# Weight loads in quarters, layer-norm tiles taken up at other slots, and first loads and products in another order, in an attention-plus-FFN block on eight cores

## The chip, the cores and the metric

The kernel runs on the 8 cores of one Trainium2 chip. Four sequences of 2048 tokens are split in pairs of cores: core `2b + p` computes the output rows `p, p+2, ...` of sequence `b` (its "own" 1024 tokens) and needs the keys and values of the other 1024 tokens too. No data passes between cores. The metric is the device time in microseconds (us) of the slowest core.

## The reference

```python
xn = layernorm(x)                                   # x: 4 x 2048 x 2048, f32
q = (xn @ Wq) as 16 heads of 128;  k = xn @ Wk;  v = xn @ Wv     # one k/v head
attn = softmax(causal(q k^T / sqrt(128)))
y = x + concat_heads(attn @ v) @ Wo + bo
y = y + (silu(xn @ w_gate^T) * (xn @ w_up^T)) @ w_down^T         # hidden 8192
```

## The kernel before

**The stream of TensorE.** The work is a list of "slots" and "backs" (`phases`, L45). A slot is 16 matmuls of 128x512 into one of four PSUM banks (`ring`): one gate, up or query tile (`group`, L452). A back is 32 tiles of 4 matmuls: the down projection of 512 hidden units (`down`), or the output projection of four heads (`wo`). Slots 0 to 15 are the gate and up tiles of the first 512 hidden units, for the own tokens 0 to 511 (tiles 0 to 3, slots 0 to 7) and 512 to 1023 (tiles 4 to 7, slots 8 to 15). Then follow `down` 0, 16 slots, `down` 1, 8 query slots, 16 slots, `down` 2, and so on, to `down` 15. A `wo` splits the 16 slots around it in 8 and 8. Slot numbers leave the backs out.

**Layer norm.** An x tile is 128 tokens by 2048. For each: `moments` on VectorE (L665: four bn_stats L668, one aggregation, an addition), `rstd` on GpSimd (L333), `shift` on VectorE (L675), `normalise` on ScalarE (L557, the pass L561 writes `xn_nat`, two buffers in `probs`), `transposes` on TensorE (L381, 8 + 8 into `turn` and `avps`), and `xnt_out`, a copy by VectorE (L679) and one by ScalarE (L564) out of PSUM. The next tile's transposes need those copies. `part` (L433) is a group over some of the tokens, for slot 0, so that it can start with two tiles.

**The other core's tiles** are numbers 8 to 15. `OTH_AT` (L37) puts the transposes of tile 8 + i before slot 16 + 2i, and its `keys_values` (L401, 32 small matmuls) right behind that slot's group; `keys_values` waits for both copies of the tile. `own_keys_values` (L417) does the same for the own tokens. `NORM_AFTER` (L40) says after which slot `moments`, `rstd`, `shift` and `normalise` of a tile stand in the programs of VectorE, GpSimd and ScalarE.

```python
        for j in range(...):             # ScalarE, L650 to L662, in short
                    if i:
                        after_slot(j - 1)        # tanh or query copy, kv_out, normalise(NORM_AFTER[j - 1])
                    if j in OTH_AT:
                        xnt_out(OTH_AT[j])
```

VectorE's loop (L790 to L803) has the same order: `after_slot(j - 1)` with moments and shift, then `xnt_out`. Each engine runs its program strictly in order.

**Attention.** From slot 40 on each slot begins with the scores of one piece of one head (`scores`, up to 1024 keys, one sub-unit), whose row maximum (VectorE), exponential (ScalarE, L611) and scaling follow. SyncE then transposes the probabilities by a DMA (L303, `probsT<-probs`), and four slots after a pair of heads is complete TensorE multiplies them with the values (`attend`, L479, `avps`). Two heads go together over 8 query tiles `tk` with 256 (tk + 1) keys, so sub-units grow to 1024 keys, in a cycle of 24 slots. The probabilities have five buffers; ScalarE waits (L607) until the one it overwrites has been transposed.

**Loads.** GpSimd issues all weight loads (f32 in HBM, bf16 in SBUF) in one in-order program, each behind a count of finished tiles `p_ring`. `load_chunk` (L320) loads one gate, up or query tile of 512 KB into a ring of eight, as soon as the one it replaces is used up. `load_back` (L326) loads the 2048 KB of a `down` or `wo` into the one buffer `wd_sb`, as soon as the back before it is done. SyncE issues the x loads, in the first stretch behind `d_gu`, the landings of chunks (L290), and at the end the output, one DMA of 1024 KB for each token tile (L307).

Of the kernel before, what the change touches and what calls it, by code (L numbers as in the profile page):

```python
# [36 lines left out]
OTH_AT = {16 + 2 * i: NT + i for i in range(NT)}  # L37
OWN_KV_AT = {11: 0, 13: 1}

NORM_AFTER = {13: NT, **{16 + 2 * i: NT + 1 + i for i in range(NT - 1)}}  # L40

# [108 lines left out]
def build_nc():  # L150
# [16 lines left out]
    with contextlib.ExitStack() as ctx:  # L167
# [119 lines left out]
        def sync_program(E):  # L287
            for t in range(NT):
                if t >= 4:
                    E.wait_ge(d_gu[t - 2], 16)  # L290
                E.dma_start(out=x_tile(t), in_=x_own_d[t * 128:(t + 1) * 128, :]).then_inc(d_own[t], 16)
            E.wait_ge(d_wkv, 16)
            for t in range(NT, 2 * NT):
                if t >= NT + 2:
                    E.wait_ge(a_xn, t - 1)
                E.dma_start(out=x_tile(t), in_=x_oth_d[(t - NT) * 128:(t - NT + 1) * 128, :]).then_inc(d_oth[t % 2], 16)
            for sub in C.subs:
                E.wait_ge(v_scale, sub.n + 1)
                if sub.pair >= 2:
                    E.wait_ge(p_av, sub.pair - 1)  # L300
                n = sub.cols // 128
                j0 = sub.key0 // 128
                E.dma_start_transpose(out=pair_T(sub.pair)[:, j0:j0 + n, sub.hh, :],  # L303
                                      in_=prob(sub)).then_inc(d_pt[sub.n % N_PROB], 16)
            E.wait_ge(p_av, len(C.pair_of))
            E.dma_start(out=bo_sb, in_=bo_d).then_inc(d_bo, 16)
            for tt in range(NT):  # L307
                E.wait_ge(v_ring, C.freed[C.k_tile["down", 15, tt, 3]][1])
                E.dma_start(out=y_d[tt * 128:(tt + 1) * 128, :],
                            in_=y_sb[:, tt * 2048:(tt + 1) * 2048]).then_inc(d_out, 16)  # L310
            E.wait_ge(d_out, 16 * NT)

        def gpsimd_program(E):
# [11 lines left out]

            def load_back(n):  # L326
                if n:
                    kind, what = C.back[n - 1]
                    E.wait_ge(p_ring, C.k_tile[kind, what, 7, 3] + 1)
                kind, what = C.back[n]  # L330
                E.dma_start(out=wd_sb[:, :], in_=(wd_d if kind == "down" else wo_d)[what]).then_inc(d_wd, 16)

# [16 lines left out]
            load_chunk(5)  # L349
            rstd(4)  # L350
            load_chunk(6)
            rstd(5)
            load_chunk(7)
            rstd(6)
            E.dma_start(out=wkv_sb, in_=wkv_d).then_inc(d_wkv, 16)
            rstd(7)
            load_back(0)


            events = [(C.chunk_end[n - N_CHUNK], 0, n) for n in range(N_CHUNK, len(C.chunk))]  # L360
            for n in range(1, len(C.back)):
                kind, what = C.back[n - 1]
                events.append((C.k_tile[kind, what, 7, 3] + 1, 1, n))
            for j, t in NORM_AFTER.items():
                events.append((C.k_slot[j] + 1, 2, t))
            for _, which, n in sorted(events):
                if which == 0:
                    load_chunk(n)
                elif which == 1:
                    load_back(n)  # L370
                else:
                    rstd(n)

        def tensor_program(E):
# [123 lines left out]
            def back(kind, what):  # L498
                n = C.back.index((kind, what))
                E.wait_ge(d_wd, 16 * (n + 1))  # L500
                if kind == "wo":
# [28 lines left out]
            part(0, 2, 4)  # L530
            group(1)
            group(2)
            transposes(4)
            group(3)
            transposes(5)
            group(4)
            group(5)
            transposes(6)
            group(6)
            transposes(7)  # L540
            group(7)
# [14 lines left out]
        def scalar_program(E):  # L556
# [84 lines left out]
            xnt_out(7)  # L641

            def after_slot(j):
# [5 lines left out]

            j = 8  # L650
            for n in [8] + [len(what) for kind, what in C.phases[2:] if kind == "slots"]:
                for i in range(n):
# [11 lines left out]
        def vector_program(E):  # L664
# [104 lines left out]
            xnt_out(3)  # L769
            after_group(0)  # L770
            after_group(1)
            moments(4)
            shift(4)
            after_group(2)
            xnt_out(4)
            after_group(3)
            moments(5)
            shift(5)
            xnt_out(5)
            after_group(4)  # L780
            after_group(5)
            moments(6)
# [3 lines left out]
            shift(7)  # L786
            after_group(6)
            xnt_out(7)
            after_group(7)
            j = 8  # L790
            for kind, what in [("slots", range(8))] + C.phases[1:]:
                if kind != "slots":
# [92 lines left out]
```

## Time and profile before

| | us |
|---|---|
| median of 3 runs | 1837.31 (1836.93 to 1980.49) |
| the profiled execution | 1841.43 |
| its span, core 5, the slowest | 1839.8 |
| the spans of the eight cores | 1811.7 to 1839.8 |
| TensorE busy, of 1839.8 | 1747.7 (95%) |
| VectorE, ScalarE busy | 1028.4, 371.0 |

The span runs from the first to the last instruction; 1.6 us of the execution lie around it. A matmul of 512 columns is shown with some 380 ns, but the next starts 216 ns after it: matmuls overlap, so what a group takes is read from where the next one starts.

### The profile page before, as it was taken

Reading aid. Unit: us, or ns where it says so; the run is one execution under the profiler, and the core shown is the slowest. Engines: PE = TensorE matmul, PEld = TensorE weight load, DVE = VectorE, ACT = ScalarE, POOL = GpSimd, SP = SyncE. Lnnn points to the kernel's source line nnn. Section 1 sums busy time; section 2 is a strip of 40 time slices with the busy share of each in tenths; the row PEclk is TensorE's granted clock in tenths of the full one; section 3 lists DMA queues with packets and bytes.
Section 4 is the critical chain, followed back from the end, with each engine's and each line's share of the span. In section 5 each row is a group of like instructions: output and inputs, shape, how many; then the busy total and the mean of one; then the engine's idle time right before and its main releaser. Section 6 shows DMA issues by size and latency. Waiting matters only on the chain.

```text
span 1839.8 us, 25627 instructions; the slowest of 8 cores (1811.7 to 1839.8 us)
## 1 busy us (share of the span) xinstructions
PE 1747.7 (95%) x8752; PEld 839.3 (46%) x8752; DVE 1028.4 (56%) x1864; ACT 371.0 (20%) x726; POOL 96.9 (5%) x186
## 2 busy tenths in 40 slices
PE   4599789997999999999999999999889999999998
PEld 2354454443444444444444444444444444444443
DVE  4326333574655666646676665576665745545625
ACT  3311320312223122133111313312203120000000
POOL 1010000000000000000000000000000000000000
PEclk8899889998999999999999999999999999999999
DMA  9484434649657475476546756636748473454224
GB/s 231 105 158 92 103 69 73 101 71 112 98 101 114 73 124 91 83 120 112 95 71 96 124 86 115 115 60 121 95 54 130 72 153 52 74 92 92 46 46 183
DMA packets 181372, 184.22 MB, mean 100 GB/s; under 512 B 156800, under 2 KB 156928, under 8 KB 175360
## 3 DMA queue, kind: packets, MB, share of 16 engines
q0 software_dynamic: 23760, 118.50, 38.3%
q1 hardware_dynamic: 157200, 63.99, 18.6%
q8 instruction: 75, 1.23, 0.3%
q14 instruction: 49, 0.40, 0.1%
q10 hardware_dynamic: 288, 0.10, 0.0%
HBM read 254.90 MB, written 8.39 MB: 143 GB/s over the span
## 4 chain that ended last, share of the span: by engine, by line
PE 90%; DVE 3%; ACT 2%; DMA 2%; issue 1%; POOL 0%; SPq 0%; DVEq 0%; ACTq 0%; POOLq 0%
PE ring L460 50%; PE ring L511 30%; PE avps L488 4%; PE score L475 3%; DMA probsT<-probs 2%; DVE ln_st L668 2%; ACT probs L561 2%; PE turn L390 1%; PE avps L390 1%; ACT probs L611 0%; DVE stats L712 0%; PE score L428 0%; PE score L421 0%; POOL ln_st L335 0%; PE ring L445 0%
## 5 line engine op out<-in xcount | busy, mean ns | idle before, releaser
L460 PE MATMUL ring<-xnT,gu_ring 128*128 128x512 bf16 x4592 | 1041.0, 383 | 0.0
L460 PEld LDWEIGHTS ring<-xnT,gu_ring 128*128 128x128 bf16 x4592 | 452.8, 99 | 530.4 <-issue 19.5
L746 DVE TENSOR_TENSOR y_sb<-y_sb,ring 128x512 f32<-128x512 f32 x640 | 436.2, 688 | 100.3 <-PE ring L511 98.8
L511 PE MATMUL ring<-wd_sb,hact 128*128 128x512 bf16 x2048 | 444.8, 379 | 0.6 <-DVE y_sb L746 0.6
L511 PEld LDWEIGHTS ring<-wd_sb,hact 128*128 128x128 bf16 x2048 | 200.2, 98 | 242.6 <-issue 1.1
L611 ACT ACTIVATE probs<-score,stats 128x1024 bf16<-128x1024 f32 (+2 forms) x192 | 171.8, 895 | 635.6 <-DVE stats L709 626.1
L709 DVE TENSOR_REDUCE stats<-score 128x1 f32<-128x1024 f32 (+3 forms) x128 | 131.1, 1024 | 123.8 <-PE score L475 117.2
L693 DVE SCALAR_TENSOR_TENSOR gated<-gated,ring 128x512 f32<-128x512 f32 x128 | 87.4, 683 | 151.4 <-ACT gated L592 151.4
L706 DVE TENSOR_TENSOR score<-score,mask_sb 128x256 f32<-128x256 f32 x128 | 55.4, 433 | 208.5 <-PE score L475 208.5
L697 DVE SCALAR_TENSOR_TENSOR hact<-gated,ring 128x512 bf16<-128x512 f32 x128 | 87.6, 684 | 141.6 <-PE ring L460 141.0
L592 ACT ACTIVATE gated<-ring 128x512 f32<-128x512 f32 x128 | 76.3, 596 | 396.6 <-PE ring L460 392.8
L511 PE MATMUL ring<-wd_sb,qaT 128*128 128x512 bf16 x512 | 111.2, 379 | 0.0
L475 PE MATMUL score<-kT,qaT 128*128 128x512 bf16 (+1 forms) x320 | 93.6, 358 | 9.1 <-ACT probs L611 9.1
L488 PE MATMUL avps<-probsT,v_sb 128*128 128x256 bf16 x576 | 76.2, 279 | 15.1 <-DMA probsT<-probs 15.1
L511 PEld LDWEIGHTS ring<-wd_sb,qaT 128*128 128x128 bf16 x512 | 50.1, 98 | 60.4
L488 PEld LDWEIGHTS avps<-probsT,v_sb 128*128 128x128 bf16 x576 | 57.2, 100 | 33.9 <-issue 19.5
L390 PE MATMUL turn<-id_sb,probs 128*128 128x128 bf16 x128 | 12.7, 259 | 59.9 <-ACT probs L561 59.9
L323 POOL DMA_DIRECT2D gu_ring<-wu_l x64 | 33.9, 530 | 463.4 <-PE ring L460 463.4
L712 DVE TENSOR_REDUCE stats<-score 128x1 f32<-128x256 f32 (+3 forms) x64 | 52.8, 825 | 6.6
L323 POOL DMA_DIRECT2D gu_ring<-wg_l x64 | 34.2, 535 | 405.8 <-PE ring L460 405.3
L475 PEld LDWEIGHTS score<-kT,qaT 128*128 128x128 bf16 x320 | 29.6, 97 | 51.2 <-issue 19.6
L610 ACT ACTIVATE stats<-stats 128x1 f32<-128x1 f32 x64 | 18.9, 295 | 136.8 <-DVE stats L714 129.0
(52 smaller groups left out, 483.3 us busy)
## 6 DMA issues: line engine op xcount, KB each, us to landing
gu_ring<-wg_l POOLq DMA_DIRECT2D x64, 512.0 KB, 6.3
gu_ring<-wu_l POOLq DMA_DIRECT2D x64, 512.0 KB, 5.7
wd_sb<-wd_l POOLq DMA_DIRECT2D x16, 2048.0 KB, 13.9
y_sb<-x_own SPq DMA_DIRECT2D x8, 1024.0 KB, 12.5
probsT<-x_oth SPq DMA_DIRECT2D x8, 1024.0 KB, 7.6
gu_ring<-wq_l POOLq DMA_DIRECT2D x16, 512.0 KB, 5.8
wd_sb<-wo_l POOLq DMA_DIRECT2D x4, 2048.0 KB, 14.2
y<-y_sb SPq DMA_DIRECT2D x8, 1024.0 KB, 3.9
```

Source lines behind the costliest of these rows:

```text
L323: E.dma_start(out=gu_ring[:, n % N_CHUNK * 2048:(n % N_CHUNK + 1) * 2048], in_=chunk_src[n]).then_inc(d_gu[n % N_CHUNK], 16)
L460: mm = E.matmul(out, w[:, dc * 128:(dc + 1) * 128], xnT[:, dc * 1024 + th * 512: dc * 1024 + (th + 1) * 512], start=(dc == 0), stop=(dc == ...
L475: mm = E.matmul(score2[:, lo:hi], qa(sub.head, sub.tk), kT[:, sub.key0 + lo: sub.key0 + hi], start=True, stop=True)
L488: mm = E.matmul(avps[:, 0:256], v_sb[:, jt * 128:(jt + 1) * 128], pair_T(pair)[:, jt, :, :], start=(jt == 0), stop=(jt == n - 1))
L511: mm = E.matmul(out, lhs, wd_sb[:, i * 2048 + es * 512: i * 2048 + (es + 1) * 512], start=(i == 0), stop=(i == 3))
L592: E.activation(gated[:, (n - 1) % 2 * 512:((n - 1) % 2 + 1) * 512], ring[k % N_RING], AF.Tanh, scale=0.5).then_inc(a_tanh, 1)
L611: E.activation(prob(sub), score2[:, 0:sub.cols], AF.Exp, bias=negm(sub), accum_out=zsum(sub)).then_inc(a_exp, 1)
L693: E.scalar_tensor_tensor(buf, buf, 1.0, ring[k % N_RING], ALU.add, ALU.mult).then_inc(v_ring, 1)
L697: E.scalar_tensor_tensor(hact[:, hq * 1024 + th * 512: hq * 1024 + (th + 1) * 512], buf, 0.5, ring[k % N_RING], ALU.mult, ALU.mult).then_i ...
L706: E.tensor_add(diagonal, diagonal, mask_sb[:, :]).then_inc(v_mask, 1)
L709: E.reduce_max(negm(sub), score2[:, 0:sub.cols], axis=AX.X, negate=True).then_inc(v_max, 1)
L746: E.tensor_add(ysl, ysl, ring[k % N_RING]).then_inc(v_ring, 1)
```

## The change

Four things are changed.

1. `load_back` loads a quarter (512 KB, one of the four 128-row blocks of the weight) at a time. The first quarter goes as before when the back ahead is done; quarter i waits for i fifths of the slots between the two backs: slots 0, 3, 6, 9 of 16, slots 0, 1, 3, 4 of 8, slots 0, 4, 9, 14 of 24. The back waits for all four.
2. `NORM_AFTER`: tiles 9 to 15 are normalised after slots 15, 17, ..., 27 instead of 16, 18, ..., 28; tile 8 after slot 13 as before. The own keys and values move from slots 11 and 13 to 13 and 15.
3. The first stretch: all eight chunks are issued before the second four own tiles are normalised, the x loads wait for other chunks, TensorE does slots 0 to 7 nearly whole before it needs tiles 6 and 7, and slots 8 to 11 are done in two halves of 256 tokens each.
4. The last token tile of the output goes out in four pieces of 256 KB, each when its columns are ready.

```diff
-OWN_KV_AT = {11: 0, 13: 1}
-NORM_AFTER = {13: NT, **{16 + 2 * i: NT + 1 + i for i in range(NT - 1)}}
+OWN_KV_AT = {13: 0, 15: 1}
+NORM_AFTER = {13 + 2 * i: NT + i for i in range(NT)}
...
             for t in range(NT):
                 if t >= 4:
-                    E.wait_ge(d_gu[t - 2], 16)
+                    E.wait_ge(d_gu[3 + (t - 4) // 2 * 2], 16)
...
-                E.wait_ge(v_ring, C.freed[C.k_tile["down", 15, tt, 3]][1])
-                E.dma_start(out=y_d[tt * 128:(tt + 1) * 128, :],
-                            in_=y_sb[:, tt * 2048:(tt + 1) * 2048]).then_inc(d_out, 16)
+                for es in range(4):
+                    if tt < NT - 1 and es < 3:
+                        continue
+                    E.wait_ge(v_ring, C.freed[C.k_tile["down", 15, tt, es]][1])
+                    lo = 0 if tt < NT - 1 else es * 512
+                    E.dma_start(out=y_d[tt * 128:(tt + 1) * 128, lo:(es + 1) * 512],
+                                in_=y_sb[:, tt * 2048 + lo:tt * 2048 + (es + 1) * 512]).then_inc(d_out, 16)
...
+            def back_key(n, i):
+                k0 = C.k_tile[(*C.back[n - 1], 7, 3)] + 1
+                k1 = C.k_tile[(*C.back[n], 0, 0)]
+                return k0 + i * (k1 - k0) // 5
...
-                kind, what = C.back[n - 1]
-                events.append((C.k_tile[kind, what, 7, 3] + 1, 1, n))
+                events += [(back_key(n, i), 1, (n, i)) for i in range(4)]
...
-            group(1)
-            group(2)
+            for j in range(1, 6):
+                group(j)
             transposes(4)
-            group(3)
+            group(6)
             transposes(5)
-            group(4)
-            group(5)
+            group(7)
+            part(8, 4, 6)
+            part(9, 4, 6)
             transposes(6)
-            group(6)
+            part(10, 4, 6)
+            part(11, 4, 6)
             transposes(7)
-            group(7)
-            E.wait_ge(v_xnt, NT)
-            E.wait_ge(a_xnt, NT)
-            for j in range(8, 16):
+            for j in range(8, 12):
+                part(j, 6, 8)
+            for j in range(12, 16):
                 slot(j)
...
             xnt_out(3)
             after_group(0)
+            after_group(2)
             normalise(4)
-            after_group(2)
+            after_group(4)
+            normalise(5)
             xnt_out(4)
-            normalise(5)
+            after_group(6)
             xnt_out(5)
-            after_group(4)
             normalise(6)
             xnt_out(6)
             normalise(7)
-            after_group(6)
             xnt_out(7)
+            after_group(8)
+            after_group(10)
```

On VectorE the moments of tile 4 stand behind group 2, those of 5 behind group 4, those of 6 and 7 behind group 7 (before: behind groups 1, 3, 5 and tile 6's copy).

TensorE in the first stretch, from group 1 to the first own keys, before (L390 is a transpose, L445 a piece of 256 tokens, L460 a group):

```order
L460 MATMUL ring<-xnT,gu_ring 128x512 x32
L390 MATMUL turn<-id_sb,probs 128x128 x8
L390 MATMUL avps<-id_sb,probs 128x128 x8
L460 MATMUL ring<-xnT,gu_ring 128x512 x16
L390 MATMUL turn<-id_sb,probs 128x128 x8
L390 MATMUL avps<-id_sb,probs 128x128 x8
L460 MATMUL ring<-xnT,gu_ring 128x512 x32
L390 MATMUL turn<-id_sb,probs 128x128 x8
L390 MATMUL avps<-id_sb,probs 128x128 x8
L460 MATMUL ring<-xnT,gu_ring 128x512 x16
```

The same place after (L399 transposes, L454 pieces, L469 groups):

```order
L469 MATMUL ring<-xnT,gu_ring 128x512 x80
L399 MATMUL turn<-id_sb,probs 128x128 x8
L399 MATMUL avps<-id_sb,probs 128x128 x8
L469 MATMUL ring<-xnT,gu_ring 128x512 x16
L399 MATMUL turn<-id_sb,probs 128x128 x8
L399 MATMUL avps<-id_sb,probs 128x128 x8
L469 MATMUL ring<-xnT,gu_ring 128x512 x16
L454 MATMUL ring<-xnT,gu_ring 128x256 x32
L399 MATMUL turn<-id_sb,probs 128x128 x8
L399 MATMUL avps<-id_sb,probs 128x128 x8
L454 MATMUL ring<-xnT,gu_ring 128x256 x32
```

Five groups instead of two now stand before tile 4's transposes, and tiles 6 and 7 have two pieces of 256 tokens before them.

ScalarE around the first two of the other core's tiles that are transposed after `down` 0 and slot 17, before (L561 normalises, L566 copies a transposed tile, L592 is tanh, L573 and L575 store keys and values):

```order
L566 COPY qaT<-avps 128x1024
L592 ACTIVATE gated<-ring 128x512
L573 CAST kT<-score 128x128
L575 CAST v_sb<-score 128x128
L561 ACTIVATE probs<-probsT,ln_st 128x2048
L592 ACTIVATE gated<-ring 128x512
L566 COPY qaT<-avps 128x1024
L573 CAST kT<-score 128x128
L575 CAST v_sb<-score 128x128
```

The same place after (L571, L576, L602, L583, L585 in the same roles):

```order
L576 COPY qaT<-avps 128x1024
L602 ACTIVATE gated<-ring 128x512
L583 CAST kT<-score 128x128
L585 CAST v_sb<-score 128x128
L602 ACTIVATE gated<-ring 128x512
L571 ACTIVATE probs<-probsT,ln_st 128x2048
L576 COPY qaT<-avps 128x1024
L583 CAST kT<-score 128x128
L585 CAST v_sb<-score 128x128
```

The normalising pass stood two instructions ahead of the copy of tile 9, and is tile 9's own; it now stands right ahead of that copy and is tile 10's.

GpSimd's loads from the end of `wo` 2 to `down` 10, before:

```order
L331 DMA wd_sb<-wd_l 128x8192
L323 DMA gu_ring<-wg_l 128x2048
L323 DMA gu_ring<-wu_l 128x2048
L323 DMA gu_ring<-wg_l 128x2048
L323 DMA gu_ring<-wu_l 128x2048
```

The same place after:

```order
L335 DMA wd_sb<-wd_l 128x2048 x2
L327 DMA gu_ring<-wg_l 128x2048
L335 DMA wd_sb<-wd_l 128x2048
L327 DMA gu_ring<-wu_l 128x2048
L335 DMA wd_sb<-wd_l 128x2048
L327 DMA gu_ring<-wg_l 128x2048
L327 DMA gu_ring<-wu_l 128x2048
```

One load of four quarters became four loads with chunks between them.

## Rows read from the trace of the kernel before

**Rows 1.** The page: the chain that ended last, shares of the span by engine.
```profile
PE 90%; DVE 3%; ACT 2%; DMA 2%; issue 1%; POOL 0%; SPq 0%; DVEq 0%; ACTq 0%; POOLq 0%
```

**Rows 2.** Cores: span and mean granted TensorE clock.
```profile
core 0: 1811.7 us, clock 0.988
...
core 5: 1839.8 us, clock 0.980
```

**Rows 3.** Waits, core 5: engine, line, releaser, us in total, times, longest.
```profile
PE turn L390 <- ACT probs L561: 59.9, 14, 14.4
...
PE avps L488 <- DMA probsT<-probs: 15.1, 2, 8.6
...
PE score L475 <- ACT probs L611: 9.1, 11, 3.1
```

**Rows 4.** Timeline of TensorE, core 5, first stretch: start, us, instructions, idle before.
```profile
36.68 8.26 PE L460 MATMUL ring<-xnT,gu_ring 128*128 128x512 bf16 x32
48.89 0.65 PE L390 MATMUL turn<-id_sb,probs 128*128 128x128 bf16 x8 [3.95 <-ACT probs L561]
...
79.73 1.01 PE L390 MATMUL turn<-id_sb,probs 128*128 128x128 bf16 x8 [7.41 <-ACT probs L561]
...
88.09 0.61 PE L390 MATMUL turn<-id_sb,probs 128*128 128x128 bf16 x8 [2.05 <-ACT probs L561]
...
88.98 17.43 PE L460 MATMUL ring<-xnT,gu_ring 128*128 128x512 bf16 x80
```

**Rows 5.** Timeline of TensorE, core 5, the other core's tiles 8, 9 and 10.
```profile
161.74 0.61 PE L390 MATMUL turn<-id_sb,probs 128*128 128x128 bf16 x8
...
162.63 3.62 PE L460 MATMUL ring<-xnT,gu_ring 128*128 128x512 bf16 x16
...
174.33 0.61 PE L390 MATMUL turn<-id_sb,probs 128*128 128x128 bf16 x8 [2.84 <-ACT probs L561]
...
175.22 5.30 PE L460 MATMUL ring<-xnT,gu_ring 128*128 128x512 bf16 x16
...
187.93 0.61 PE L390 MATMUL turn<-id_sb,probs 128*128 128x128 bf16 x8 [2.17 <-ACT probs L561]
```

**Rows 6.** Windows, core 5: TensorE busy, granted clock, DMA share, GB/s.
```profile
176.00:177.00 1.00, 1.00 (x4) 0.50 1.14 156
```

**Rows 7.** Timeline of ScalarE, core 5: a copy in the first stretch, a normalising pass later.
```profile
32.15 1.01 ACT L566 COPY xnT<-avps 128x1024 bf16<-128x1024 bf16 x1 [2.21 <-PE avps L390]
...
171.98 2.09 ACT L561 ACTIVATE probs<-probsT,ln_st 128x2048 bf16<-128x2048 f32 x1 [3.59 <-DVE ln_st L677]
```

**Rows 8.** The chain in order of time: start, us; the end of tile 15's slot.
```profile
263.88 0.89 PE score L408 x16
...
269.12 27.63 PE ring L511 x128
```

**Rows 9.** Timeline of TensorE, core 5: a long wait in attention, and an undisturbed product.
```profile
454.90 3.14 PE L488 MATMUL avps<-probsT,v_sb 128*128 128x256 bf16 x14 [8.57 <-DMA probsT<-probs]
...
1495.62 1.69 PE L488 MATMUL avps<-probsT,v_sb 128*128 128x256 bf16 x14
```

**Rows 10.** The page's DMA issues: count, KB each, median us to landing.
```profile
wd_sb<-wd_l POOLq DMA_DIRECT2D x16, 2048.0 KB, 13.9
...
y<-y_sb SPq DMA_DIRECT2D x8, 1024.0 KB, 3.9
```

**Rows 11.** Landings of probability transposes: core 0 in 1290 to 1326, core 5 in 1305 to 1332.
```profile
DMA to landing us min/median/max: 4.1/4.8/11.0
...
DMA to landing us min/median/max: 11.0/15.1/18.3
```

**Rows 12.** Landings of weight chunks: core 0 in 1290 to 1326, core 5 in 1305 to 1332.
```profile
DMA to landing us min/median/max: 5.3/6.6/11.6
...
DMA to landing us min/median/max: 12.6/14.0/14.8
```

**Rows 13.** Timeline of SyncE, core 5: the last output DMA.
```profile
1835.67 0.33 SPq L309 DMA_DIRECT2D y<-y_sb  x1
```

More of the change, by code:

```diff
@@ L307, in sync_program @@
             for tt in range(NT):
-                E.wait_ge(v_ring, C.freed[C.k_tile["down", 15, tt, 3]][1])
-                E.dma_start(out=y_d[tt * 128:(tt + 1) * 128, :],
-                            in_=y_sb[:, tt * 2048:(tt + 1) * 2048]).then_inc(d_out, 16)
-            E.wait_ge(d_out, 16 * NT)
+                for es in range(4):
[5 more added lines that the diff above has]
+                                in_=y_sb[:, tt * 2048 + lo:tt * 2048 + (es + 1) * 512]).then_inc(d_out, 16)
+            E.wait_ge(d_out, 16 * (NT + 3))
         def gpsimd_program(E):
@@ L324, in load_chunk, with load_back @@
                             in_=chunk_src[n]).then_inc(d_gu[n % N_CHUNK], 16)
-            def load_back(n):
+            def load_back(n, i):
                 if n:
-                    kind, what = C.back[n - 1]
-                    E.wait_ge(p_ring, C.k_tile[kind, what, 7, 3] + 1)
+                    E.wait_ge(p_ring, back_key(n, i))
                 kind, what = C.back[n]
-                E.dma_start(out=wd_sb[:, :], in_=(wd_d if kind == "down" else wo_d)[what]).then_inc(d_wd, 16)
+                E.dma_start(out=wd_sb[:, i * 2048:(i + 1) * 2048],
+                            in_=(wd_d if kind == "down" else wo_d)[what][:, i * 2048:(i + 1) * 2048]).then_inc(d_wd, 16)
+            def back_key(n, i):
+                k0 = C.k_tile[(*C.back[n - 1], 7, 3)] + 1
+                k1 = C.k_tile[(*C.back[n], 0, 0)]
+                return k0 + i * (k1 - k0) // 5
             def rstd(t):
@@ L349, in gpsimd_program @@
             load_chunk(5)
-            rstd(4)
             load_chunk(6)
-            rstd(5)
             load_chunk(7)
-            rstd(6)
+            for t in range(4, 8):
+                rstd(t)
             E.dma_start(out=wkv_sb, in_=wkv_d).then_inc(d_wkv, 16)
-            rstd(7)
-            load_back(0)
+            for i in range(4):
+                load_back(0, i)
             events = [(C.chunk_end[n - N_CHUNK], 0, n) for n in range(N_CHUNK, len(C.chunk))]
             for n in range(1, len(C.back)):
-                kind, what = C.back[n - 1]
-                events.append((C.k_tile[kind, what, 7, 3] + 1, 1, n))
+                events += [(back_key(n, i), 1, (n, i)) for i in range(4)]
             for j, t in NORM_AFTER.items():
@@ L369, in gpsimd_program @@
                 elif which == 1:
-                    load_back(n)
+                    load_back(*n)
                 else:
@@ L499, in back @@
                 n = C.back.index((kind, what))
-                E.wait_ge(d_wd, 16 * (n + 1))
+                E.wait_ge(d_wd, 64 * (n + 1))
                 if kind == "wo":
@@ L648, in after_slot @@
                     normalise(NORM_AFTER[j])
-            j = 8
-            for n in [8] + [len(what) for kind, what in C.phases[2:] if kind == "slots"]:
+            j = 12
+            for n in [4] + [len(what) for kind, what in C.phases[2:] if kind == "slots"]:
                 for i in range(n):
@@ L769, in vector_program @@
             xnt_out(3)
-            after_group(0)
-            after_group(1)
+            for j in range(3):
+                after_group(j)
             moments(4)
             shift(4)
-            after_group(2)
-            xnt_out(4)
             after_group(3)
+            after_group(4)
             moments(5)
             shift(5)
+            after_group(5)
+            xnt_out(4)
+            after_group(6)
             xnt_out(5)
-            after_group(4)
-            after_group(5)
+            after_group(7)
             moments(6)
@@ L786, in vector_program @@
             shift(7)
-            after_group(6)
             xnt_out(7)
-            after_group(7)
-            j = 8
-            for kind, what in [("slots", range(8))] + C.phases[1:]:
+            for j in range(8, 12):
+                after_group(j)
+            j = 12
+            for kind, what in [("slots", range(4))] + C.phases[1:]:
                 if kind != "slots":
```

## The prediction

> **What bounds the kernel now.** I read the page first. The chain that ended last is TensorE for 90% of the span [rows 1], so only what lets TensorE start earlier, or keeps it at full clock, is worth anything, and the question is where TensorE waits. The table of waits names three places [rows 3]: 59.9 us for normalised tiles before their transposes; 15.1 us, in two waits, for transposed probabilities; 9.1 us for exponentials. Then the spans of the cores [rows 2]: core 5 takes 1839.8 us, core 0, with the same program, 1811.7. The timeline shows what core 5 has more: a wait of 8.57 us before an attention product of query tile 6 [rows 9], and later one more (15.1 - 8.57 = 6.5) before such a product. As the metric is the slowest of eight cores, these rare events are part of the result. Last I read, piece by piece, the two stretches that the change reorders [rows 4 to 8].
>
> **The first stretch (part 3 of the change).** Before, TensorE is idle for 3.95, 7.41, 7.41 (tile 5, a row like tile 6's) and 2.05 us ahead of tiles 4 to 7 [rows 4]: 20.8 us. Slots 7 to 11 end at 88.98 + 17.43 = 106.4, at 3.45 us a group. I rebuild the new order from such pieces. Groups 1 and 2 end at 44.9 as before [rows 4]; groups 3, 4, 5 take 10.35: 55.3. From the end of a gate group to the transposes of the tile whose moments stand behind it are 8.1 us (166.25 to 174.33 [rows 5]): tile 4, now behind group 2, is ready at 53.0, no wait. Transposes 0.9, group 6: 59.65. Tile 5 stands behind group 4 (51.85); 8.1 later it could go, but group 4's tanh now queues behind tile 4's pass on ScalarE (0.75), and the second half of the transposes waits for tile 4's copy behind tile 5's pass (0.35): wait 1.35. Transposes and group 7: 65.35. Tile 6 stands behind group 7: 7.4 us as before [rows 4], and TensorE has two half slots, 3.45 us, to fill it: wait 3.95. From tile 6's transposes to tile 7's it was 88.09 - 79.73 = 8.36 [rows 4]; that chain is the same: 72.8 + 8.36 = 81.1. Then 0.9, the copy of 1.01 [rows 7] and 0.2 to start before the last four halves: 83.2, and 6.9 for these: slots 8 to 11 end at 90.1 instead of 106.4, **-16.3**. Products of 256 columns are no slower per column: 14 take 1.69 [rows 9]. If the clock falls once more, 1.7 us are lost; if tile 6's transposes run at full clock, tile 7 comes 0.4 sooner: -14.5 to -17. Loads: TensorE waits for none in the whole trace [rows 3]. Chunks 6 and 7 are issued sooner, two x tiles one chunk later; I cost this at 0, up to +3 if chunk 7 is late for group 7. The load for `down` 0 starts 7 us sooner (tile 7 at 81.1 for 88.09) for a use 16 us sooner; that takes 9 us of its cover and, I assume, leaves some. The own keys move behind slots 13 and 15: nothing waits for them before slot 40, and their 7 us (16 x 0.216 + 64 x 0.056, from rows 4 and 8) cover VectorE's moments of tile 9, which would otherwise hold the first tiles of `down` 0.
>
> **The other core's tiles (part 2).** Before, tile 9's pass starts at 171.98 and takes 2.09 [rows 7]: it ends 11.44 us after group 16 started at 162.63, and the transposes wait 2.84 us for it [rows 5]. Without waits these 16 slots would take 16 x 3.45 + 8 x 0.89 + 16 x 0.89 = 76.6 us [rows 4, 5, 8]; they took 269.12 - 161.74 = 107.4. Now tile 9 is normalised before `down` 0, and its transposes follow slot 17 at once. But the order shows what stands there instead: on ScalarE, and on VectorE alike, tile 10's chain comes between the tanh of slot 17 and the copy of tile 9, and `keys_values` behind group 18 waits for both copies. From the start of group 17: 11.44 until tile 10's pass ends, 0.92 for the copy (1.01 less the overlap), 0.15 to start: 12.5. TensorE has done group 17, the transposes and group 18 by 7.8, and waits 4.7. Keys and values take 1.8: 14.3 us for two slots. Behind such a wait the granted clock is 0.50, 1.2 GHz, for some us [rows 6], and group 18 took 5.30 for 3.62 [rows 5]: add 1.7, 16.0. Behind an up group the chain is 0.7 shorter (tile 10 waited 2.17, tile 9 2.84 [rows 5]): 15.3. Six such periods are 93.9; with 6.15 before the first and 13.0 behind the last, 113.1: **+5.7**. The stall moves from seven transposes to six `keys_values`, each longer, since the next two groups no longer share the wait. If the clock stayed up it would be -4.5; at 0.5 us more for each wait, +8.7.
>
> **Quarters (part 1).** A load of 2048 KB takes 13.9 us [rows 10], 3.5 a quarter, and shares the DMA engines with the transposes for that time. In a bad stretch these do not recover: on core 5 a transposition lands after 15.1 us and a chunk after 14.0, at a place of the program where core 0 has 4.8 and 6.6 [rows 11, 12]. The two events cost 15.1 [rows 3]; some 6 of the 9.1 us for exponentials (the longest is 3.1, the small ones recur on all cores); and 1.45 twice, since the product behind the wait took 3.14 instead of 1.69 [rows 9]: 24 us, all but 4 of the distance to core 0. Now no load holds the queue for more than 3.5 us. Behind `down` 2 the quarters go at slots 0, 3, 6, 9, and the large transposes meet half of the load before them. Behind `wo` 2 they go at slots 0, 1, 3, 4, which thins the load little. I take the first event as gone and the second as mostly gone, **-20**, between 0 and -24; growth is rival B. The 60 more issues cost GpSimd about half a microsecond each, where it idles. A back's last quarter is issued four slots (14 us) ahead of it at the least and takes 3.5.
>
> **The end (part 4).** The last DMA is issued at 1835.67 [rows 13] and lands 3.9 us later, with 1024 KB [rows 10]. The last piece has a quarter of the bytes: the gain is 0 if all of it is latency and 2.9 if none is. I take **-1.3**, near the middle.
>
> **Sum.** 1839.8 - 16.3 + 5.7 - 20 - 1.3 = 1807.9, with the 1.6 us around the span 1809.5. The profiled execution was 1841.4, 4 above the median of 1837.3. The long waits vary from run to run and the rest hardly does, so with most of them gone I give 1809.5 for the median too.
>
> **Rivals.**
> A: the waits for transposes stay. For it: on core 5 the chunks alone, behind the big load, stood at 14.0 [rows 12]. Against it: core 0 has the same chunks and no such wait. 1841.4 - 16.3 + 5.7 - 1.3 = 1829.5. The Trainium skill (DMA: Bandwidth & Descriptors, Queues, rings and completion order) says that a DMA engine takes turns between queues packet by packet. By that rule transposes lose turns for as long as anything is queued beside them, cut in pieces or not, and the bytes are the same; that speaks for A. The trace agrees so far that both kinds slow down together [rows 11, 12].
> B: slower. Quarters now lie beside large transposes in each of the eight cycles of 24 slots. If each cycle brings an event of 12 us (half of 24), n of them cost 12n against 24 + 11.9: slower than before from the fourth on, and with all eight 1841.4 - 11.9 - 24 + 96 = 1901.5. For it: the mechanism is in the trace. Against it: the product comes four slots behind the last scores, and a quarter is 3.5 us.
> C: tile 10's chain does not delay tile 9's copy. The 16 slots then take 76.6 instead of 107.4: 1809.5 - 5.7 - 30.8 = 1773. The longer lead speaks for it, the order on both engines against it.
>
> **Chances.** The forecast with its spread 0.68, A 0.20, B 0.05, C 0.07. A measurement of this kernel can tell about 2%, 36.7 us, from no change, so faster is below 1800.6: C, and 0.13 of the forecast (all events gone, 1805.5, and the clock kind in the second part). Slower is above 1874, six events of B: 0.03. Faster 0.20, same 0.77, slower 0.03. The range goes from 1797 (events gone, +5.7 near 0, full gain at the end) to just past A, 1831.
>
> **What would show it.** Right: slots 8 to 11 end near 90, with waits near 4 us ahead of tile 6 and near 2 ahead of tile 7; the `keys_values` of tiles 9 to 14 each start after a wait of 4 to 5 us, their transposes after none, and the 16 slots take some 113 us; transposes at the ends of the cycles land in 3 to 8 us on every core, and the cores' spans lie within 10 us. I am wrong if the two reordered stretches together gain much over 11, or if waits for `probsT` of over 2 us come up in more than two places on a core.

## The result: about 2% slower, and the profile after

The changed kernel takes 1880.28 us (median of 4 runs, 1862.59 to 1886.19) against 1839.95 for the kernel before in the same comparison. The ratio is 1.021, with an interval of 1.012 to 1.030: the whole interval lies above 1, but it does not decide whether the loss reaches 2%. The time is far outside the forecast range of 1797 to 1831. In some executions of every kernel the cores of one die show a lower clock and take longer; the medians below count these runs too, the ratios and intervals leave them out. The profiled execution took 1886.19 us; its slowest core is core 4, with a span of 1884.6.

The page, the chain that ended last, and further down its DMA issues:

```profile
PE 85%; DMA 7%; DVE 3%; issue 2%; ACT 2%; SPq 1%; POOL 0%; DVEq 0%; ACTq 0%; POOLq 0%
...
wd_sb<-wd_l POOLq DMA_DIRECT2D x64, 512.0 KB, 7.3
```

DMA has gone from 2% of the chain [rows 1] to 7%, and a quarter of a load lands after 7.3 us, where I had divided 13.9 [rows 10] by four. The cores (span, granted clock), which answer to [rows 2]:

```profile
core 4: 1884.6 us, clock 0.970
...
core 6: 1828.9 us, clock 0.984
```

The spread over the cores has grown from 28 to 56 us, and all eight run the same program. The waits on core 4 (us in total, times, longest), which answer to [rows 3]:

```profile
PE avps L497 <- DMA probsT<-probs: 57.1, 9, 13.9
PE turn L399 <- ACT probs L571: 29.4, 6, 15.4
PE score L417 <- ACT qaT L576: 25.1, 6, 4.5
...
PE score L484 <- ACT probs L621: 5.8, 11, 1.2
```

Waits for normalised tiles and their copies: 59.9 before, 29.4 + 25.1 = 54.5 now. Waits for transposed probabilities: 15.1 before, 57.1 now; seven of the nine are longer than 3 us and two shorter than 1. The two reordered stretches together bring a little; the loss is in attention. Two of the nine waits, from the timeline of TensorE on core 4:

```profile
462.47 3.15 PE L497 MATMUL avps<-probsT,v_sb 128*128 128x256 bf16 x14 [13.94 <-DMA probsT<-probs]
...
1110.01 3.57 PE L497 MATMUL avps<-probsT,v_sb 128*128 128x256 bf16 x16 [11.74 <-DMA probsT<-probs]
```

As in [rows 9], the product behind such a wait runs at half clock: 3.15 us for 1.69.

**Why these transposes are late.** Both kernels are read on core 4 now, ahead of the attention product at the end of the first cycle. Before: the landing of the whole `down` 3 load, issued at 414.3, and the landings of the transposes issued in 424 to 431.

```profile
wd_sb<-wd_l POOLq DMA_DIRECT2D x1, 2048.0 KB, 14.2
...
DMA to landing us min/median/max: 7.2/7.7/8.1
```

After: the transposes issued in 428 to 452, then the quarters of the load issued in 429 to 443.

```profile
DMA to landing us min/median/max: 12.3/16.3/21.5
...
DMA to landing us min/median/max: 11.7/15.6/19.5
```

The 30 us of the large transposes as a whole (stretch, its length, TensorE busy, granted clock, DMA share, GB/s), before and after:

```profile
424.00:454.00 30.00, 29.64 (x153) 1.00 0.85 142
```

```profile
428.00:458.00 30.00, 18.34 (x90) 0.90 1.19 121
```

Before, the load is issued when the back ahead of it ends, at 414.3, and no transposition is issued after 390.2, 4 us into that back, until 425.3: 11 of the load's 14.2 us are over by then. The first pair still lands after 7 to 8 us, and the next are back at 3. What follows, large transposes and weight chunks, already takes 0.85 of the DMA engines' time. Now two of the four quarters, issued at 429.4 and 442.8, come into that same stretch (the last comes behind the long wait, at 473.2). There the engines are busy for 1.19 (a share above 1, so overlapping packets are each counted), fewer bytes move (121 GB/s for 142), transposes land after 16 us, and TensorE is idle for nearly 12 of 30.

### The profile page after: what moved, and what is told of

Same layout as the page of the kernel before. It is cut to its first block, busy times and chain, and to the rows that moved or that the text cites. A ratio compares the mean times of both kernels' runs of the same rounds, so it can differ in the third digit from the quotient of the medians.

```text
span 1884.6 us, 25892 instructions; the slowest of 8 cores (1828.9 to 1884.6 us)
## 1 busy us (share of the span) xinstructions
PE 1757.6 (93%) x8816; PEld 854.1 (45%) x8816; DVE 1026.9 (54%) x1864; ACT 370.6 (20%) x726; POOL 128.5 (7%) x246
## 3 DMA queue, kind: packets, MB, share of 16 engines
q0 software_dynamic: 32400, 118.50, 40.3%
## 4 chain that ended last, share of the span: by engine, by line
PE 85%; DMA 7%; DVE 3%; issue 2%; ACT 2%; SPq 1%; POOL 0%; DVEq 0%; ACTq 0%; POOLq 0%
PE ring L469 45%; PE ring L520 29%; DMA probsT<-probs 6%; PE avps L497 4%; PE score L484 3%; DVE ln_st L680 1%; PE ring L454 1%; PE score L417 1%; PE score L421 1%; DMA y_sb<-x_own 1%; DMA gu_ring<-wg_l 1%; SPq L303 0%; ACT probs L621 0%; DVE stats L724 0%; PE score L437 0%
## 5 line engine op out<-in xcount | busy, mean ns | idle before, releaser
L469 PE MATMUL ring<-xnT,gu_ring 128*128 128x512 bf16 x4528 | 1020.4, 381 | 0.0
L469 PEld LDWEIGHTS ring<-xnT,gu_ring 128*128 128x128 bf16 x4528 | 444.9, 98 | 519.0 <-issue 11.6
L721 DVE TENSOR_REDUCE stats<-score 128x1 f32<-128x1024 f32 (+3 forms) x128 | 131.0, 1024 | 136.7 <-PE score L484 130.0
L602 ACT ACTIVATE gated<-ring 128x512 f32<-128x512 f32 x128 | 76.4, 597 | 402.3 <-PE ring L469 390.8
L497 PE MATMUL avps<-probsT,v_sb 128*128 128x256 bf16 x576 | 81.9, 293 | 57.1 <-DMA probsT<-probs 57.1
L335 POOL DMA_DIRECT2D wd_sb<-wd_l x64 | 34.1, 534 | 513.7 <-PE ring L520 382.9
L484 PEld LDWEIGHTS score<-kT,qaT 128*128 128x128 bf16 x320 | 29.6, 97 | 47.9 <-issue 16.3
```

The costliest lines, as they stand in the source:

```text
L469: mm = E.matmul(out, w[:, dc * 128:(dc + 1) * 128], xnT[:, dc * 1024 + th * 512: dc * 1024 + (th + 1) * 512], start=(dc == 0), stop=(dc == ...
L484: mm = E.matmul(score2[:, lo:hi], qa(sub.head, sub.tk), kT[:, sub.key0 + lo: sub.key0 + hi], start=True, stop=True)
L497: mm = E.matmul(avps[:, 0:256], v_sb[:, jt * 128:(jt + 1) * 128], pair_T(pair)[:, jt, :, :], start=(jt == 0), stop=(jt == n - 1))
L602: E.activation(gated[:, (n - 1) % 2 * 512:((n - 1) % 2 + 1) * 512], ring[k % N_RING], AF.Tanh, scale=0.5).then_inc(a_tanh, 1)
L721: E.reduce_max(negm(sub), score2[:, 0:sub.cols], axis=AX.X, negate=True).then_inc(v_max, 1)
```

## The experiments

Theory S (spread): the quarters cost time because of where they are issued, beside the large transposes. Rivals: the cut itself (more issues, smaller DMAs), or one of the other parts. Later runs ask where a load may stand, and what is left to gain. Time is the median; the ratio is to the kernel before in the same comparison, with a 95% interval. Diffs are against the changed kernel unless another is named.

**1. Quarters alone.** The changed kernel with parts 2, 3 and 4 undone.

```diff
-NORM_AFTER = {13 + 2 * i: NT + i for i in range(NT)}
+NORM_AFTER = {13: NT, **{16 + 2 * i: NT + 1 + i for i in range(NT - 1)}}
...
```

> The kernel before with part 1 alone: weight loads of down and output in quarters, spread. Theory S (a quarter beside the large transposes starts a spell in which transposes and chunks both land late, on every core and in several of the eight cycles): 30 to 60 us slower than before, 1870 to 1895, with five or more waits for probsT of over 2 us on the slowest core. Rival I (the harm comes only from the new order, which shifts the attention part against the loads of the neighbouring core): within 10 us of before.

Measured: 1876.98 us, ratio 1.020 (1.016 to 1.024), +37 us by the ratio. Waits on its slowest core:

```profile
PE avps L495 <- DMA probsT<-probs: 54.4, 8, 18.5
```

The quarters alone bring the loss and its waits.

**2. Whole loads, the rest of the change kept.**

```diff
-                events += [(back_key(n, i), 1, (n, i)) for i in range(4)]
+                kind, what = C.back[n - 1]
+                events.append((C.k_tile[kind, what, 7, 3] + 1, 1, n))
...
```

> The changed kernel with the loads whole again, as before; parts 2, 3 and 4 stay. Theory S: the first stretch gives 16, the other core's tiles cost 6, the end gives 1, so 8 to 14 us faster than before (1825 to 1832), with at most two places of long waits for probsT. Rival I: 1860 or more, with the long waits of the changed kernel.

Measured: 1833.12 us, ratio 0.997 (0.995 to 0.999). Parts 2 to 4 together gain 5 to 6 us; I had given them -11.9.

**3. The other core's tiles alone**: the kernel before with the new `NORM_AFTER` and `OWN_KV_AT`, the first two lines of the diff of the change.

> The kernel before with part 2 alone (tiles 9 to 15 normalised after slots 15, 17 to 27, own keys after slots 13 and 15). By the prediction the stretch from tile 8's transposes to down 1 takes 113 us instead of 107, and the time is 4 to 8 us above before. Rival: the longer lead helps when the first stretch is unchanged, 20 to 30 us below before.

Measured: 1849.13 us, ratio 1.006 (1.004 to 1.008), +10 us. The six waits of the changed kernel are there alone:

```profile
PE score L408 <- ACT qaT L566: 25.1, 6, 4.5
```

**4. Quarters, but all four issued at once**, as soon as the back ahead is done: the cut without the spread.

```diff
-                return k0 + i * (k1 - k0) // 5
+                return k0
```

> The changed kernel with all four quarters issued together when the back ahead is done, so the loads are cut but not spread. Theory S: as with whole loads, 1825 to 1835. Rival P (the cut itself does the harm: more and smaller packets, more completions): as the changed kernel, 1865 to 1885.

Measured: 1834.69 us, ratio 0.995 (0.992 to 0.998), like run 2. The rival of the cut falls: 80 DMAs instead of 20 for the down and output weights cost nothing measurable. This kernel differs from the changed one in the places of the quarters alone, and the loss is gone.

**5. The place without the cut**: run 2, with the whole load issued a quarter of the way to its back (slot 4 of 16, 2 of 8, 6 of 24).

```diff
+            def back_key(n):
+                k0 = C.k_tile[(*C.back[n - 1], 7, 3)] + 1
+                k1 = C.k_tile[(*C.back[n], 0, 0)]
+                return k0 + (k1 - k0) // 4
...
```

> Whole loads as in e2_whole_loads, but each issued a quarter of the way into its stretch (slot 4 of 16, 2 of 8, 6 of 24). If what counts is that the load lies beside the large transposes, cut or not (theory S), this is slower than e2 by 20 us or more (1850 to 1890), with long waits for probsT in several of the eight cycles. If only the number of separate loads over the stretch counts (rival P), it stays within 8 us of e2's 1833.

Measured: 1986.57 us, ratio 1.081 (1.076 to 1.087). Waits on its slowest core:

```profile
PE score L480 <- ACT probs L617: 85.1, 14, 18.2
PE avps L493 <- DMA probsT<-probs: 58.6, 7, 11.1
```

This is far above the 1850 to 1890 expected. Uncut loads in those places cost some 155 us more than in run 2 (ratios 1.081 and 0.997), over three times what the quarters cost. Transposes are now so late that the five buffers of probabilities stay taken: ScalarE waits for one, and TensorE for ScalarE. A late place is enough for a loss, without any cut.

**6. The copies first.** Run 2, in which VectorE and ScalarE copy a transposed tile out of PSUM before they take up the next tile's chain. This removes what delayed `keys_values`; it is rival C made true.

```diff
-            def after_slot(j):
+            def after_slot(j, copy=False):
...
+                if copy and j + 1 in OTH_AT:
+                    xnt_out(OTH_AT[j + 1])
...
```

> e2_whole_loads with the copies of a tile of the other core put ahead of the next tile's chain in the programs of VectorE and ScalarE. By the prediction's account of part 2 the six waits of keys_values go: 80 us or less instead of 113 to 116 from tile 8's transposes to down 1, and 1795 to 1808 in all, 30 below e2. Rival: the chain of the next tile is then too late for its own transposes and the waits come back there, above 1820.

Measured: 1797.63 us, ratio 0.977 (0.972 to 0.982). TensorE from tile 8's transposes to `down` 1, core 2:

```profile
150.11 0.61 PE L392 MATMUL turn<-id_sb,probs 128*128 128x128 bf16 x8
...
159.69 0.61 PE L392 MATMUL turn<-id_sb,probs 128*128 128x128 bf16 x8
160.59 3.62 PE L462 MATMUL ring<-xnT,gu_ring 128*128 128x512 bf16 x16
164.04 1.06 PE L410 MATMUL score<-qaT 128*128 128x128 bf16 x16
...
226.80 3.40 PE L513 MATMUL ring<-wd_sb,hact 128*128 128x512 bf16 x15
```

No waits, the clock never falls, and 226.80 - 150.11 = 76.7 us, the time that the prediction gives these slots without waits.

**7. Quarters only where it is calm**: spread in the five stretches that have no attention beside them, at once elsewhere.

```diff
-                return k0 + i * (k1 - k0) // 5
+                spread = n <= 1 or C.back[n] in [("down", s) for s in (13, 14, 15)] or C.back[n] == ("wo", 3)
+                return k0 + (i * (k1 - k0) // 5 if spread else 0)
```

> The changed kernel, with the quarters spread only in the five stretches without attention (ahead of down 1, wo 2's successor stretch wo 3, down 13, 14 and 15), issued together elsewhere. Theory S: no harm from these, as e4_quarters_at_once and e2, 1825 to 1838. Rival (spreading itself delays a back or another engine): 5 us or more above these.

Measured: 1834.66 us, ratio 0.995 (0.992 to 0.999), again like run 2. Where nothing else needs the DMA engines, spreading neither costs nor gains.

**8. A quarter of the bytes**, at the places of the changed kernel. From the second back on, this kernel leaves out three quarters of the down and output weights.

```diff
+                hi = (i + 1) * 2048 if n == 0 else i * 2048 + 512
...
```

> The changed kernel with the same four loads at the same slots, each of a quarter of its columns only: from the second back on, 512 instead of 2048 columns of each block are loaded, the rest of the weight buffer keeps old values (this leaves out three quarters of the down and output weights). If the volume beside the transposes starts the spells, they go: 1805 to 1828. If it is the turns of a further queue entry or its completion, they stay: 1860 or more.

Measured: 1813.54 us, ratio 0.987 (0.984 to 0.991). Its waits for transposes:

```profile
PE avps L498 <- DMA probsT<-probs: 1.5, 1, 1.5
```

GpSimd's DMA queue (packets, MB, share of the engines), in the changed kernel and here:

```profile
q0 software_dynamic: 32400, 118.50, 40.3%
...
q0 software_dynamic: 32400, 88.62, 31.8%
```

Same number of DMAs and of packets, same places, fewer bytes: the waits are gone. What delays the transposes is the bytes in flight beside them, not the issues or the waits on GpSimd. It is also faster than run 2 by 17 to 20 us (by the ratios, or the medians), so loads placed as before still cost something.

**9. Past the large transposes.** Run 6, with the loads for `down` 3, 8 and 12, whose first slots come with the last large transposes of a cycle, issued eight slots later.

```diff
+                return k0 + (8 if C.back[n] in [("down", s) for s in (3, 8, 12)] else 0)
```

> e6_copies_first, with the whole loads for down 3, 8 and 12, whose stretches begin right with the large transposes (sub-unit 16 of the 24 of a cycle), issued 8 slots later, when these are through. Theory S: the spell near 410 us goes, the one behind wo 2 (near 1280) stays on some cores, so the slowest core gains little: 1785 to 1798. Rival (a load late in its stretch always costs, as in e5): above 1815.

Measured: 1841.04 us, ratio 1.000 (0.998 to 1.002): 43 us worse than run 6. Waits of core 1:

```profile
PE avps L492 <- DMA probsT<-probs: 46.3, 5, 15.3
```

On every core there are three waits of 10.7 to 15.3 us near 430, 1035 and 1490, one for each moved load, and on four cores more near 1310. My placing was wrong.

**10. The same, and `wo` 2 one stretch later** (`WO_IN` 10 to 11), so that no stretch of eight slots lies in the large transposes near 1300 us.

```diff
-WO_IN = {5: 0, 7: 1, 10: 2, 13: 3}
+WO_IN = {5: 0, 7: 1, 11: 2, 13: 3}
```

> e9 with wo 2 moved from the middle of s = 10 to the middle of s = 11, so that no load of 8 slots begins at sub-unit 16 behind it. Theory S: no waits for probsT of over 2 us in the second half of attention either, cores within 6 us of each other, 1768 to 1780. Rival: another load meets the large transposes and the time stays above 1787.

Measured: 1824.24 us, ratio 0.991 (0.988 to 0.994). The three waits stay, the ones near 1310 are gone. On core 6, the moved load, issued at 407.5, and the two transposes issued beside it, at 409.8 and 411.3. These are the last of the cycle and large, 1024 keys each, so eight slots were not past the large ones:

```profile
DMA to landing us min/median/max: 20.0/20.0/20.0
```

```profile
DMA to landing us min/median/max: 20.7/21.0/21.3
```

**11. The first stretch and the end alone**: run 2 with `NORM_AFTER` as before (the own keys stay at 13 and 15).

```diff
-NORM_AFTER = {13 + 2 * i: NT + i for i in range(NT)}
+NORM_AFTER = {13: NT, **{16 + 2 * i: NT + 1 + i for i in range(NT - 1)}}
```

> e2_whole_loads with tiles 9 to 15 normalised after slots 16 to 28 as before, so of the change only parts 3 and 4 are left (and the own keys behind slots 13 and 15). By the prediction 17 us below before, 1819 to 1826; the stretch of the other core's tiles takes 104 to 107 us again. If slots 8 to 11 end later than the forecast 90.1, the gain is smaller by that: 93.5 in e2 would make it 14.

Measured: 1825.45 us, ratio 0.992 (0.989 to 0.995), -15 to -17 us. Run 2 is 8 to 12 us slower (by the medians, or each against its own runs of before), which is what part 2 costs by this comparison.

**12. Two slots more**: run 10 with 10 for 8. By theory S as I then held it only large transposes suffer, so the waits should have gone.

```diff
-                return k0 + (8 if C.back[n] in [("down", s) for s in (3, 8, 12)] else 0)
+                return k0 + (10 if C.back[n] in [("down", s) for s in (3, 8, 12)] else 0)
```

> e10_past_and_wo_moved with the three delayed loads issued after 10 slots instead of 8, that is behind the landing of the last transposes of the cycle (T22 and T23, issued 2 us after the load in e10 and landing 21 us later). Theory S: the three waits of 11 to 15 us on every core go, all cores within 8 us of each other, 1768 to 1782 in all, the fastest of the study. Rival (delaying a whole load in an attention stretch costs a wait wherever it is put): 1800 or more.

Measured: 1805.18 us, ratio 0.981 (0.978 to 0.984). Waits of 8 to 12 us stay near 435 and 1040 on every core; those near 1490 are gone. Core 2, the wait, the load issued at 413.6, and the two small transposes issued at 415.3 and 419.0, of 256 and 512 keys:

```profile
437.44 0.58 PE L492 MATMUL avps<-probsT,v_sb 128*128 128x256 bf16 x2 [11.71 <-DMA probsT<-probs]
```

```profile
wd_sb<-wd_l POOLq DMA_DIRECT2D x1, 2048.0 KB, 20.5
```

```profile
DMA to landing us min/median/max: 18.4/20.2/21.9
```

"Only large ones" falls: small transposes, too, land only some 3 us behind the whole load beside them, as the large ones of run 10 land 4 to 5 us behind theirs. They are harmless only where their product comes later than that.

**13. Copies first, loads at their old places, `wo` 2 moved**: run 6 with `WO_IN` 10 to 11 (the diff of run 10).

> e6_copies_first with wo 2 moved to s = 11 and no load delayed. If a load is harmless only in the quiet time directly behind a back, before the next transposes (theory Q), and the stretch at sub-unit 16 behind wo 2 was the worst of these, the waits near 1280 go and only those near 410 stay: 1778 to 1792, at least 5 us below e6. If the gain of e10's second half came from its delayed loads (theory S as it stood), waits come up again behind 1270 and the time is that of e6, 1795 or more.

Measured: 1791.27 us, ratio 0.973 (0.971 to 0.975), the lowest here, with an interval that overlaps those of runs 6 and 14. The cores of its profiled execution, 1778.04 us, and the waits on core 4:

```profile
core 0: 1766.7 us, clock 0.996
...
core 4: 1776.4 us, clock 0.994
```

```profile
PE score L477 <- ACT probs L614: 5.5, 10, 2.1
PE avps L490 <- DMA probsT<-probs: 1.6, 1, 1.6
```

The cores lie within 10 us here; run 6 had single waits of 9 to 16 us for exponentials near 1280 on three cores, and these are gone. But this is its quickest execution by 10 us: in the five others the slowest core lies 18 to 24 us above the quickest, so waits must have come up there that no trace shows.

**14. Quarters beside small transposes only**: run 6 with spread quarters before `down` 6, `wo` 1 and `down` 11, at once elsewhere.

```diff
+                spread = C.back[n] in [("down", 6), ("wo", 1), ("down", 11)]
+                return k0 + (i * (k1 - k0) // 5 if spread else 0)
```

> e6_copies_first with loads in quarters, spread only in three stretches that begin with the smallest transposes of a cycle (ahead of down 6, wo 1 and down 11), issued together in all others. Theory S (only large transposes suffer): no waits of over 2 us in these three stretches, 1792 to 1802. Theory Q (any transposition lands about when the load in flight lands, a quarter is short enough to be hidden by the four slots of slack unless transposes are large): transposes beside a quarter land in 6 to 10 us instead of 3 to 5, and no or one wait, the same time. A wait of over 4 us in two of the three stretches would speak against both.

Measured: 1792.64 us, ratio 0.975 (0.972 to 0.977). No waits in those three stretches. The one left, near 400 to 418 on cores 5 and 7, lies where the quarters go at once, as in run 6:

```profile
PE avps L498 <- DMA probsT<-probs: 11.7, 1, 11.7
```

Spread quarters beside small transposes are borne: on core 0, from 712 to 790, the transposes land after 2.3 to 6.3 us, sooner than the 6 to 10 that theory Q gave them. They bring nothing that run 13 has not.

## Why the prediction was wrong

The failed step is the paragraph "Quarters (part 1)", **-20** between 0 and -24, and the weight of 0.05 given to rival B. Alone, the quarters cost +37 (run 1): 57 of the 71 us between 1809.5 and 1880.3. Another 8 are what the other three parts fell short (-4.0 for -11.9, below); the last 6 no run explains, and the four executions of the changed kernel lie 24 us apart. Point by point:

- "A load of 2048 KB takes 13.9 us, 3.5 a quarter", and "now no load holds the queue for more than 3.5 us". The 13.9 is the landing time of loads that are alone for most of their way. A quarter takes 7.3 at the median of all and 11.7 to 19.5 in the bad stretch, beside transposes and chunks. I divided a time measured in one surrounding and used it in another.
- I took the two events before as caused by the load's size and never asked what the old place was worth. The place was the good one: hardly any transposes during a back, and the first some 11 us behind the load's issue. Runs 4 and 5 separate the two: the cut at the old place costs nothing measurable, the uncut load at a new place some 155 us against run 2.
- Against B I wrote that "the product comes four slots behind the last scores, and a quarter is 3.5 us". Four slots are 14 us; transposes that land after 16 to 21 us use that up. B's mechanism came true, with seven long waits of 3.5 to 13.9 us, 8.0 in the mean. The profiled execution, 1886.19, lies between six and seven of B's events of 12 us: 1841.4 - 11.9 - 24 + 72 = 1877.5 and 1889.5.
- The sum closes for all that comes behind the other core's tiles. Windows of TensorE from the start of `down` 1 to the end, core 5 before and core 4 after:

```profile
268.95:1839.80 1570.85, 1541.06 (x7425) 0.99 0.57 95
...
265.73:1884.60 1618.87, 1550.75 (x7425) 0.98 0.59 93
```

It takes 48.0 us more. Waits for transposes give 57.1 - 15.1 = +42.0 and waits for exponentials 5.8 - 9.1 = -3.3. The same 7425 matmuls keep TensorE busy for 9.7 us more, with the granted clock at 0.50 behind the long waits. Together that is +48.4.

**The first stretch (part 3).** Order and waits came as forecast; TensorE on core 4, which answers to [rows 4]:

```profile
73.71 1.01 PE L399 MATMUL turn<-id_sb,probs 128*128 128x128 bf16 x8 [3.89 <-ACT probs L571]
...
82.04 0.61 PE L399 MATMUL turn<-id_sb,probs 128*128 128x128 bf16 x8 [2.50 <-ACT probs L571]
...
84.65 9.77 PE L454 MATMUL ring<-xnT,gu_ring 128*128 128x256 bf16 x64 [1.56 <-ACT xnT L576]
94.26 7.07 PE L469 MATMUL ring<-xnT,gu_ring 128*128 128x512 bf16 x32
```

3.89 us ahead of tile 6 (forecast 3.95), 2.50 ahead of tile 7 (near 2). But slots 8 to 11 end at 94.26, not 90.1. Of these 4.2 us, 0.9 were lost by tile 7's transposes (82.04 for 81.1) and 0.5 behind them; the last four halves took 9.6 us instead of 6.9. The clock was full for tile 7's transposes, fell right behind them, and stayed down over the third wait, 1.56 for the copy, until 90. Windows of TensorE:

```profile
82.00:83.00 1.00, 0.96 (x16) 1.00 1.12 188
...
86.00:88.00 2.00, 2.00 (x11) 0.50 1.09 156
...
90.00:92.00 2.00, 2.00 (x20) 0.99 1.05 150
```

So -12.1 instead of -16.3; of the fall of the clock the forecast had allowed 1.7 and it cost 2.7. It does not come on every core. The same halves on core 3, with waits of 3.89, 1.00 and 1.56, ran at full clock:

```profile
81.88 7.15 PE L454 MATMUL ring<-xnT,gu_ring 128*128 128x256 bf16 x64 [1.56 <-ACT xnT L576]
```

There slots 8 to 11 end at 88.86, on core 2 at 90.18, on the other six between 91.7 and 94.3.

**The other core's tiles (part 2).** The mechanism was right to a few tenths. TensorE on core 4, which answers to [rows 5], then ScalarE:

```profile
159.34 0.61 PE L399 MATMUL turn<-id_sb,probs 128*128 128x128 bf16 x8
160.23 3.62 PE L469 MATMUL ring<-xnT,gu_ring 128*128 128x512 bf16 x16
...
168.37 1.71 PE L417 MATMUL score<-qaT 128*128 128x128 bf16 x16 [4.52 <-ACT qaT L576]
169.87 1.91 PE L421 MATMUL score<-qaT 128*128 128x128 bf16 x16
...
183.59 1.86 PE L417 MATMUL score<-qaT 128*128 128x128 bf16 x16 [3.84 <-ACT qaT L576]
```

```profile
165.23 2.09 ACT L571 ACTIVATE probs<-probsT,ln_st 128x2048 bf16<-128x2048 f32 x1 [4.98 <-DVE ln_st L689]
167.23 0.99 ACT L576 COPY qaT<-avps 128x1024 bf16<-128x1024 bf16 x1
```

The transposes follow at once, and `keys_values` waits 4.52 and 3.84 us (forecast 4.7 and 4.0) for the copy that stands behind tile 10's pass. The size was low, and the term is the 1.7 us of half clock behind each wait: keys and values themselves ran at half clock, 1.71 + 1.91 us for 2 x 0.89 [rows 8], and so did part of the group behind them. It came to 2.2 us for each of the six waits. 116.0 us instead of 113.1, +8.6 instead of +5.7, 8 to 12 by run 11 against run 2, 10 by run 3; "0.5 us more for each wait, +8.7" is what came.

**The end (part 4).** VectorE's last addition and SyncE's last issue, core 4:

```profile
1880.06 0.69 DVE L758 TENSOR_TENSOR y_sb<-y_sb,ring 128x512 f32<-128x512 f32 x1 [0.18 <-PE ring L520]
```

```profile
1880.97 0.58 SPq L313 DMA_DIRECT2D y<-y_sb  x1
```

From that issue to the end of the span it is 1884.6 - 1880.97 = 3.6 us for 256 KB; it was 1839.8 - 1835.67 = 4.1 for 1024 KB [rows 13]. Nearly all of it is latency: -0.5 instead of -1.3.

**Rival A** had named the better reason and the wrong size. The Trainium skill (DMA: Bandwidth & Descriptors, Queues, rings and completion order) says that a DMA engine takes turns between its queues packet by packet. By it the cut changes nothing, and runs 2 and 4 agree (1833.12 and 1834.69 us). It does not follow that the place changes nothing either, which is how I used it in A, at 1829.5: with the same bytes, runs 4 and 5 lie some 158 us apart (ratios 0.995 and 1.081).

**Not settled.** Why a transposition beside a load, a small one too, lands only behind the load: turns between queues and plain engine time would both look so, and the load on another queue wasn't tried. Part of the time passes in the issue itself: SyncE spent 16.7 us in the issue of the second transposition of run 10, where the first took 1.4, and up to 11.0 in the changed kernel's stretch of 428 to 452; whether that is cause or consequence is open too. How much the loads of the other cores add wasn't tried. Nor is it known which cores get the waits near 410 us that runs 6 and 14 have left; run 13 had none in its profile, with the same loads there.

## What to carry to other kernels

A load's landing time belongs to what else is in flight: before a transfer is moved or spread, read the landings and the DMA share of the stretch where it is to go, not its median over the program. A big load right behind the moment in which its buffer comes free may already stand in the quietest stretch there is. And where a longer lead for one stage is wanted, look at what it puts ahead of the next copy out of PSUM on the same engine: the lead alone cost 10 us, and putting the copy first then gained 36.

## What the runs showed of the hardware

- Transposes issued 2 to 5 us behind a 2048 KB load landed 3 to 5 us behind it, whatever their size: those of 1024 keys after 20.7 to 21.3 us beside a load of 20.0 (run 10), those of 256 and 512 keys after 18.4 to 21.9 beside 20.5 (run 12).
- Loads of a quarter of the bytes, in as many packets (32400) and at the same places, left no wait for a transposition over 1.5 us, for 57.1 us in nine waits with all the bytes (run 8).
- Four DMAs of 512 KB issued together cost the kernel no more than one of 2048 KB (1834.69 and 1833.12 us, ratios 0.995 and 0.997).
- In the same 30 us of the program the DMA engines were busy for 0.85 at 142 GB/s before and for 1.19 at 121 GB/s after.
- After waits of 3.89, 2.50 and 1.56 us core 4's TensorE stood at 0.50 (1.2 GHz) until 5 us after the third wait had ended: 64 pieces of 256 columns took 9.6 us. After waits of 3.89, 1.00 and 1.56 core 3's ran them at full clock in 7.0.
